# Attention with a mixture of experts on eight cores: scale spreads and expert tiles reordered in the tail

### What does this kernel compute?

```python
def reference(x, ...):                       # x: 16 images of 96 x 32 x 32
    x = x + attention(group_norm(x))         # 8 heads of 12, softmax over 1024 tokens
    return x + mixture(group_norm(x))

def mixture(x, gate_w, gate_b, w1, b1, w2, b2):   # 4 experts, hidden 96, top 2
    scores = softmax(x_flat @ gate_w + gate_b)    # per token
    top_v, top_i = top_k(scores, 2)
    top_w = softmax(top_v)
    wmap = top_w.T.reshape(2, b, h, w)
    present = (top_i[:, :, None] == arange(4)).any(0)       # over all tokens
    coef = einsum('ke,kbhw->ebhw', present, wmap)
    hdn = relu(einsum('bchw,edc->ebdhw', x, w1) + b1)
    y = einsum('ebdhw,eod->ebohw', hdn, w2) + b2
    return einsum('ebohw,ebhw->bohw', y, coef)
```

### Which lines change?

The first image's spreads become jobs of slots 73 and 74; the scale is no longer turned. A diagonal matrix (identity times the scale of a token) is built for each block of 128 tokens, by GpSimd for the first image and VectorE for the second, and a matrix of ones times it gives the spread. In the tail the mixes are dealt out anew, three hidden tiles of the second image precede its gate, and its spreads follow all three mixes of its first half.

```diff
-TAIL = ((None, 1, 0, 0), (SLOTS, 1, 0, 1), (SLOTS + 0.5, 1, 0, 0), (SLOTS + 1, 0, 2, 1), (SLOTS + 2, 1, 0, 1),
-        (SLOTS + 3, 2, 0, 3), (SLOTS + 4, 0, 0, 0))
+TAIL = ((None, 1, 0), (SLOTS, 1, 1), (SLOTS + 0.5, 1, 0), (SLOTS + 1, 2, 0), (SLOTS + 2, 1, 0), (SLOTS + 3, 0, 4))
...
-        put(TURN, "turn", 0)
+        for half in range(HALVES):
+            put(TURN + half, "spread", 0, half)
...
-        put(SLOTS + 5, "turn", 1)
...
                 def spread(b, half):
+                    pe.wait_ge(set_up, 3)
+                    pe.wait_ge(diag_ready[b], half + 1)
                     turn("spread", b, half)
-                    spread_to(b, half, MISC).then_inc(misc_ready, 1)
+                    pe.matmul(ps[0:C, MISC, :], ones[:, 0:C], den[half][:], start=True, stop=True).then_inc(misc_ready, 1)
...
                     for i in range(BLK * HALVES):
                         half, blk = divmod(i, BLK)
-                        if i < HALVES:
-                            pe.wait_ge(first_spread_out, i + 1)
+                        if blk == 0:
+                            pe.wait_ge(h_xn, HALVES + half + 1)
+                        if i == BLK:
+                            do_jobs(SLOTS + 4)
                         wait(pe, hid_out, i - ROT + 1)
                         pe.matmul(ps[:, SC + i % ROT, :], w1_sb[:, blk * P:(blk + 1) * P],
                                   xn[:, 1, half * HALF:(half + 1) * HALF], start=True, stop=True).then_inc(hid_ready, 1)
-                    do_jobs(SLOTS + 5)
                     for blk in range(BLK):
                         mix(BLK * HALVES + blk)
-                        if blk < HALVES:
-                            do_jobs(SLOTS + 6 + blk)
+                    for half in range(HALVES):
+                        do_jobs(SLOTS + 6 + half)
                     do_jobs(SLOTS + 8)
... (ScalarE)
-                if mixing:
-                    for half in range(HALVES):
-                        act.wait_ge(first_spread, half + 1)
-                        nc.scalar.copy(scale_c[:, 0, half * HALF:(half + 1) * HALF],
-                                       ps[0:C, SC + half, :]).then_inc(first_spread_out, 1)
                 deviation(3)
-                gate_exp(1)
...
                     for i in range(BLK * HALVES):
                         if i == BLK:
-                            weight_exp(1)
+                            gate_exp(1)
                         relu(i)
+                    weight_exp(1)
... (VectorE)
+                def diagonal(b, half):
+                    dve.wait_ge(scale_ready, b + 1)
+                    nc.vector.tensor_tensor(
+                        den[half][:].rearrange("p (t q) -> p t q", q=P), identity[:].unsqueeze(1).broadcast_to([P, QT, P]),
+                        scale[:, b, half * QT:(half + 1) * QT].unsqueeze(2).broadcast_to([P, QT, P]),
+                        ALU.mult).then_inc(diag_ready[b], 1)
...
                 for slot in (SLOTS + 0.5, SLOTS + 1, SLOTS + 2, SLOTS + 3):
+                    if slot == SLOTS + 1 and mixing:
+                        finish(0, 0)
                     do_jobs(slot)
                 inverse(3)
                 for half in range(HALVES):
                     normalise(3, half).then_inc(h_xn, 1)
                 if mixing:
-                    for half in range(HALVES):
-                        finish(0, half)
+                    finish(0, 1)
                 do_jobs(SLOTS + 4)
                 gate_choice(1)
                 gate_weights(1)
+                if mixing:
+                    for half in range(HALVES):
+                        diagonal(1, half)
                 gate_flags(1)
... (GpSimd)
+                if mixing:
+                    todo[GATE + 5] = [(diagonal, 0), (diagonal, 1)]
```

More of the change, by code:

```diff
@@ L253, in attention_mixture_kernel @@
         spread_sb = sb("spread_sb", [P, P])
-        one_row_sb = sb("one_row_sb", [KT, KT, C])
         ones = sb("ones", [P, P])
@@ L268, in attention_mixture_kernel @@
         scale = sb("scale", [P, OWN, KT])
-        scale_t = sb("scale_t", [KT, OWN, P])
         pres = sb("pres", [P, OWN, K, E])
@@ L326, in attention_mixture_kernel @@
         den_ready, on_ready = sem("den_ready"), sem("on_ready")
-        first_spread, first_spread_out = sem("first_spread"), sem("first_spread_out")
+        diag_ready = [sem(f"diag_ready{b}") for b in range(OWN)]
         h_xn, e_in, e_out = sem("h_xn"), sem("e_in"), sem("e_out")
@@ L336, in attention_mixture_kernel @@
         WEIGHTS = ((wv_sb, wv), (identity, ident), (wp_sb, wp), (gw_sb, gw), (w1_sb, w1), (b1_sb, b1), (w2_sb, w2),
-                   (b2_sb, b2), (spread_sb, spread_den), (one_row_sb, one_row))
+                   (b2_sb, b2), (spread_sb, spread_den))
         W_ALL = 16 * (len(WEIGHTS) + 1)
@@ L700, in run_pass @@
                 does = {"mean": mean, "dev": dev_, "v": v, "max": max_, "proj": proj, "den": den_,
-                        "inverse den": inverse_den, "gate": gate, "hidden": hidden, "turn": turn_, "spread": spread,
-                        "count": count}
+                        "inverse den": inverse_den, "gate": gate, "hidden": hidden, "spread": spread, "count": count}
                 def do_jobs(slot):
@@ L821, in run_pass @@
                     prob_v(ALL - 1, j)
-                done, spreads = 0, 0
-                for slot, more, halves, idle in TAIL:
+                done = 0
+                for slot, more, idle in TAIL:
                     do_jobs(slot)
@@ L828, in run_pass @@
                             mix(n)
-                        for half in range(spreads, spreads + halves):
-                            spread_first(half)
                     done += more
-                    spreads += halves
                     keep_warm(idle, SC + 2)
@@ L930, in max_ @@
                     nc.scalar.copy(mts[0:rows], ps[0:rows, MISC, 0:P]).then_inc(misc_out, 1)
-                def turn_(b):
-                    left("turn", b)
-                    nc.scalar.copy(scale_t[:, b], ps[0:KT, MISC, 0:P]).then_inc(misc_out, 1)
                 def spread(b, half):
@@ L938, in spread @@
                     nc.scalar.copy(scale_c[:, b, half * HALF:(half + 1) * HALF], ps[0:C, MISC, :]).then_inc(misc_out, 1)
-                does = {"v": v, "max": max_, "turn": turn_, "spread": spread}
+                does = {"v": v, "max": max_, "spread": spread}
                 def do_jobs(slot):
@@ L1045, in run_pass @@
                         if i == BLK:
-                            weight_exp(1)
+                            gate_exp(1)
                         relu(i)
-                    for slot in range(SLOTS + 5, SLOTS + 8):
-                        do_jobs(slot)
+                    weight_exp(1)
+                    for half in range(HALVES):
+                        do_jobs(SLOTS + 6 + half)
                 else:
+                    gate_exp(1)
                     weight_exp(1)
@@ L1250, in finish @@
                     dve.wait_ge(y_ready, n + last + 1)
[L1251 to L1254, removed]
+                    dve.wait_ge(misc_out, number["spread", b, half] + 1)
                     nc.vector.scalar_tensor_tensor(out=res[:, b, to], in0=ps[0:C, Y_BANKS[n + last], cols], scalar=b2_sum[:],
@@ L1481, in normalise_out, with diagonal @@
                     nc.gpsimd.tensor_tensor(on[half][:], acc_sb[half][:], den[half][:], ALU.mult).then_inc(on_ready, 1)
+                def diagonal(half):
+                    pool.wait_ge(w_in, W_ALL)
+                    pool.wait_ge(scale_ready, 1)
+                    nc.gpsimd.tensor_tensor(
+                        den[half][:].rearrange("p (t q) -> p t q", q=P), identity[:].unsqueeze(1).broadcast_to([P, QT, P]),
+                        scale[:, 0, half * QT:(half + 1) * QT].unsqueeze(2).broadcast_to([P, QT, P]),
+                        ALU.mult).then_inc(diag_ready[0], 1)
                 todo = {}
```

### Where does the old version spend its time?

The page is one execution under the profiler, slowest core; times in us unless marked ns, Lnnn a source line. Parts: engine busy times, 40 slices in busy tenths (PEclk is TensorE's granted clock), DMA queues, the critical chain, the costliest instruction groups (busy, mean ns, idle before and its releaser), DMA issues.

```text
span 276.7 us, 3827 instructions; the slowest of 8 cores (272.9 to 276.7 us)
## 1 busy us (share of the span) xinstructions
PE 263.7 (95%) x1327; PEld 92.9 (34%) x1327; DVE 196.6 (71%) x423; ACT 168.9 (61%) x330; POOL 55.1 (20%) x75
## 2 busy tenths in 40 slices
PE   5999999489999999999999999999999999999993
PEld 1324445222323323233232232233232422245551
DVE  3665457357888898887989889799999243625854
ACT  2264344356776778776767777667677767735430
POOL 9633302370093020040002004001021400000300
PEclk9985557959999999999999999999999999999998
DMA  6211556400036507210000001000000000000102
GB/s 150 59 57 59 143 136 162 130 1 2 0 91 178 162 11 191 64 41 1 2 0 3 5 2 40 2 0 1 5 2 9 33 2 0 0 2 0 57 1 63
DMA packets 8247, 12.93 MB, mean 47 GB/s; under 512 B 3368, under 2 KB 5288, under 8 KB 7792
## 3 DMA queue, kind: packets, MB, share of 16 engines
q1 hardware_dynamic: 8000, 12.54, 16.8%
q10 hardware_dynamic: 224, 0.11, 0.2%
HBM read 9.30 MB, written 3.19 MB: 45 GB/s over the span
## 4 chain that ended last, share of the span: by engine, by line
PE 92%; DVE 3%; issue 2%; DMA 1%; ACT 0%; SPq 0%
PE ps L769 23%; PE ps L729 22%; PE ps L744 18%; PE ps L685 4%; PE ps L574 4%; PE ps L583 3%; PE ps L563 2%; PE ps L593 2%; PE ps L841 2%; PE ps L651 2%; PE ps L604 2%; PE ps L662 1%; PE ps L618 1%; DMA X<-in_x 1%; PE ps L644 1%
## 5 line engine op out<-in xcount | busy, mean ns | idle before, releaser
L1018 ACT ACTIVATE probs<-ps 128x512 f32<-128x512 f32 x256 | 133.2, 599 | 48.8 <-PE ps L729 48.8
L1314 DVE TENSOR_REDUCE hm<-ps 128x1 f32<-128x512 f32 x224 | 140.2, 682 | 27.2 <-PE ps L744 27.0
L729 PE MATMUL ps<-Qs,Ks 111*128 111x512 bf16 x256 | 95.7, 388 | 4.7 <-issue 4.5
L744 PE MATMUL ps<-Ks,Qs 108*128 108x512 bf16 x224 | 86.8, 392 | 0.2 <-DVE hm L1314 0.2
L769 PE MATMUL ps<-probs,V 128*32 128x512 f32 x512 | 68.3, 605 | 0.0
L729 PEld LDWEIGHTS ps<-Qs,Ks 111*128 111x128 bf16 x256 | 24.7, 99 | 73.1 <-ACT probs L1018 44.5
L1435 POOL TENSOR_TENSOR mparts<-mts,ones 16x128 bf16<-16x128 f32 x16 | 6.2, 390 | 131.3 <-ACT mts L930 130.7
L744 PEld LDWEIGHTS ps<-Ks,Qs 108*128 108x128 bf16 x224 | 22.4, 100 | 29.1 <-DVE hm L1314 14.2
L583 PE MATMUL ps<-den,on 12*128 12x512 f32 x32 | 19.0, 1033 | 0.0
L769 PEld LDWEIGHTS ps<-probs,V 128*32 128x32 f32 x512 | 10.1, 108 | 24.9 <-ACT probs L1018 24.0
L1160 DVE CUSTOM_DVE_ANT_0 probs<-ps,probs 128x512 f32<-128x512 f32 x16 | 10.7, 689 | 10.5 <-PE ps L583 10.0
(11 more groups left out here) (133 smaller groups left out, 194.6 us busy)
## 6 DMA issues: line engine op xcount, KB each, us to landing
Ks<-k_scratch SPq DMA_DIRECT2D x12, 288.0 KB
Qs<-q_scratch SPq DMA_DIRECT2D x24, 144.0 KB
k_scratch<-parts_all SPq DMA_DIRECT2D x6, 192.0 KB, 2.9
q_scratch<-parts_all SPq DMA_DIRECT2D x3, 288.0 KB, 3.4
X<-in_x SPq DMA_DIRECT2D x4, 192.0 KB, 5.0
den<-r_scratch SPq DMA_DIRECT2D x3, 256.0 KB
out<-res SPq DMA_DIRECT2D x3, 192.0 KB, 2.2
Qs<-mparts SPq DMA_DIRECT2D x24, 4.0 KB, 1.7
```

The source lines that it names most:

```text
L729: mm = pe.matmul(ps[:, bank, n * queries:(n + 1) * queries], Ks[0:ROWS, b, g, j, kt * P:(kt + 1) * P], Qs[0:ROWS, b, half, g, j, tile * P: ...
L744: pe.matmul(ps[:, MXB + m % ROT, :], Qs[0:PAIRS, b, half, g, h, qt * P:(qt + 1) * P], Ks[0:PAIRS, b, g, h, kh * HALF:(kh + 1) * HALF], sta ...
L1018: nc.scalar.activation(probs[:, a % 2, j, :], ps[:, SCORE_BANKS[HG * a + j], :], ACT.Exp, scale=SCALE).then_inc(exp_done, 1)
L1314: nc.vector.tensor_reduce(hm[u % 2][:, h, qt, kh:kh + 1], ps[:, MXB + n % ROT, :], AX.X, ALU.max).then_inc(max_done, 1)
```

### How long did it take before?

| what | value |
|---|---|
| median of 3 runs | 278.15 us (277.99 to 278.44) |
| profiled execution's own time | 278.54 us |
| span of its slowest core (core 5) | 276.7 us |
| TensorE busy, share of the span | 263.7 us, 95% |
| TensorE's share of the chain that ended last | 92% |
| granted TensorE clock, 230 to 274 us | 1.00 in every stretch of 4 us |
| second image's flags on VectorE (gate_flags) | 263.14 to 266.70 us |
| VectorE's L1204, 32 columns, while GpSimd's L1511 runs | 258.94 us, 1.17 us long |
| last matmul of the last mix, end | 271.98 us |

### What did the forecast say?

The prediction took TensorE, busy without a gap from the last attention slots to its last matmul, as the bound. From 278.15 us it added 1.6, took off 0.2 and added 1.7: about 281.2 us, range 279.6 to 282.4.

### Did it help?

The edit cost 1.4% of the run time.

The kernel after the change is slower: 282.6 us as the median of six runs (281.37 to 283.78) against 278.4 us of before in the same six rounds. The ratio is 1.0144 with a 95% interval of 1.0116 to 1.0173, about 4.0 us.

The account below looks back on a forecast made before the run.

Parts of the forecast that it names:

- two jobs of the size of a hidden tile in the last two attention slots cost 1.6 us: Slots 73 and 74: a full job each, the first image's spreads, costs 0.75 and 0.87 us, 1.6 us together.
- the way from projection to the gate's input gives back 0.2 us: Tail, projection to mean: two mixes replace the spreads; 0.2 us allowed for that and the dropped warming matmuls.
- the rest of the tail grows by 1.7 us: Second image's stretch: reordered tiles, gate and spreads; copies from one bank uncovered, about 0.95 us twice; net plus 1.7 us.
- The 0.3 us that an earlier relu was to save: Second image's hidden tiles ahead of its gate: TensorE's work only reordered, and relu starting earlier saves about 0.3 us.
- both the flags and the copies end near the same point: Ahead of the count: gate's weights end some 2 us later, two diagonals precede the flags, which end near the copies.
- The strongest way to a time that isn't slower: Slots 73 and 74 absorb their jobs, bank's waits vanish behind earlier relu and unhindered gate: about 277.8 us; faster 0.06.
- Its other half: Second image's gate, in the way to a time not slower: no longer held up by GpSimd's adds; no separate size.

### Why was the prediction right about the direction and 1 us short?

The main cause of the 4.0 us is that the change fills TensorE where it had no room and opens gaps where it had none. The last two attention slots, which now carry a spread each, grew by 1.6 us, and the tail (from the first mix to the last) by 0.9 us at full clock; another 1.2 us on the mean core is TensorE's clock falling to half on more cores. These three sum to the 3.7 us by which the mean core's span grew between the two profiled executions (274.7 to 278.4); over all runs it grew by 4.0 (274.5 to 278.5). With the first image's spreads back in the tail, the gate ahead of the tiles and the second image's spreads between the mixes, so that only the diagonals were kept, the kernel took 276.9 us, under the 278.5 of before: the diagonals themselves are no part of the loss.

- The prediction said that two jobs of the size of a hidden tile in the last two attention slots cost 1.6 us, as TensorE sets the length of a slot that carries one. That was right: both slots went to 2.83 us, together 5.66 against 4.04. With the two spreads put back in the tail the slots took 1.97 and 1.96 us, and the kernel, with idle stretches filled in both cases, went from 1.0099 to 1.0015 of before.

- It said that the way from projection to the gate's input gives back 0.2 us. That term was mis-sized: it gives back 0.7. On core 3 of either execution the mean's matmul follows the projection after 2.84 instead of 3.17 us, the next after 1.11 instead of 1.25, and the first matmul on the normalised image after 2.32 instead of 2.54.

- It said that the rest of the tail grows by 1.7 us, because both spreads and the count go through one bank and no mix covers the copies any more. The size was right: from the first matmul on the normalised image to the last mixes core 3 takes 14.2 instead of 12.6 us. The mechanism was right in the main: TensorE waits 0.76 us for the copy between the two spreads and 1.12 us ahead of the count. With the gate put back ahead of the hidden tiles the tail shrank by only 0.5 us, and the count still waited for the copy; with the spreads put between the mixes as well it shrank by a further 1.7 us. The 0.3 us that an earlier relu was to save inside this term did not show: without the gate the six tiles took 5.3 us on core 3, against 5.4 before. The prediction had both the flags and the copies end near the same point, and in the trace they do: the count waited for the flags, which ended at 269.20 us, half a microsecond after the second copy.

- It has no term for TensorE's clock, which had been granted at 1.00 on the slowest core throughout its tail before. That is the step that failed, and why 281.2 us came out 1.4 us under the measured median of 282.6 (the ratio applied to 278.15 gives 282.2). After the change four cores of eight fell to half clock right after the gate, and three of these again at the last mixes: on the slowest core three hidden tiles then took 4.45 us instead of 2.82, the last mixes 4.34 instead of 2.81. The tail of the mean core grew by 2.1 us, that of a core at full clock by 0.9; the difference is the 1.2 us. With the idle stretches filled by warming matmuls the second fall vanished on all cores, and the kernel took 281.5 instead of 282.6 us, though the intervals of the two ratios overlap. On TensorE's clock the Trainium skill, "TensorE: Matmul & The Clock Gate", section "A second HAM failure mode: psum-queue depth-cycling", describes frequent short idle moments between groups of matmuls as enough to make the clock swing between its two levels. The second fall agrees with that in part: it came behind waits of 0.76 and 1.12 us and went when they were filled, but the four cores that had not fallen before kept 1.00 through the same two waits.

- The forecast came this near to the result partly by luck. It had the tail at plus 1.5 us (1.7 less 0.2), and at full clock the tail grew by 0.9; this overshoot of 0.6 us hid part of the 1.2 us that it had left out for the clock.

- The first fall, after the gate's 16 matmuls of four columns, is not explained by the waits. In four traces TensorE gets only warming matmuls while the image is normalised (after the change, and in the three derived kernels that keep the first spreads in the attention slots); there this fall came on 17 of 32 cores. In four others it gets two mixes and three warming matmuls (before, and in the three traces of kernels with the first image's spreads back in the tail); there it came on 6 of 32. The two groups also differ in where the first spreads stand, and what of the two keeps the clock up was not separated.

- The strongest way to a time that isn't slower was that the slots absorb the jobs and the waits vanish. Neither happened. Its other half, that the gate is no longer held up by GpSimd's adds, did come true: VectorE's small operation that had taken 1.17 us beside such an add took 0.19. What that saved was more than used up, since the gate now came behind three tiles and the flags behind two diagonals; counted from the first mix, the flags ended 2.9 us later than before (24.8 against 21.9 us) and set the start of the count.

What stays open is some 0.3 us of the 4.0, 1.0 us of the 1.8 by which the kernel that keeps only the diagonals beats the one before, and why the slowest core can suffer more than the mean: with the gate ahead of the tiles and the spreads between the mixes, but the first spreads still in the attention slots, the kernel was 1.8 us over before while the mean core was 1.2 us over (275.7 against 274.5). With falls on three cores of eight instead of one, the slowest of eight is more often one that fell; that was not tested by itself.

### What carries over to other kernels?

A job is free in a slot only if another engine sets that slot's length; compare the spacing of slots that carry such a job with those that don't (2.83 against about 2.0 us here) before moving one in. When work items share one PSUM bank, keep an independent matmul between them, as long as the copy that empties the bank and its handoffs (0.76 us of waiting per spread here): apart from seven warming matmuls that filled the waits, the same instructions in an order that puts a mix behind each spread took 1.7 us less than with all three mixes ahead of both spreads. When a chain that bounds the kernel loses its filler, look at the granted clock as well as at the waits, and on all cores: before the change the slowest core showed 1.00 throughout its tail, while two of the other seven had a fall there.

### What did the runs show of the hardware that was not expected?

Warming matmuls did not keep the clock up where mixes seemed to: nine of them, 2.1 us long, filled the wait for the normalised image, and five cores of eight still fell to 0.50 after the gate, whether three hidden tiles stood between (5 of 8) or the gate came at once (5 of 8).

A small VectorE operation on two operands in SBUF was held until GpSimd's add was over. Before, L1204 took 1.17 us for 32 columns, from 258.94 us to 260.11, while GpSimd added until 260.06; after, the same operation without the add beside it took 0.19 us. Seven of the eight cores before show 1.17 to 1.19 us; on the eighth, where less of the add was left, it took 0.53. The Trainium skill, "GPSIMD Engine Reference", section "1. Specifications", says that the two engines share their way to SBUF and that VectorE contends when it has two SBUF inputs; these traces agree. The adds on core 5 before, and the operation on core 3 after:

```profile
257.58 2.48 POOL L1511 TENSOR_TENSOR res<-res,X 96x512 f32<-96x512 f32 x2 [38.58 <-DVE res L1255]
...
260.54 0.19 DVE L1176 TENSOR_TENSOR gl<-gl,gt 128x32 f32<-128x32 f32 x1
```

VectorE's projection (L1141 after the change), with one operand in PSUM, and its statistics, with one input, ran at 0.69 us each although the former, and half of the latter, ran beside such an add; they take 0.68 to 0.69 us without one too.
